# A two-layer decoder on eight cores: six tiles of the attention output quantised in the last steps, context weights loaded in the stage, squares of keys summed on POOL

## The chip, the cores and the metric

The kernel runs on 8 cores of one Trainium2 chip, one launch, all cores with the same program. Each core computes 128 rows of the output. The time is that of the slowest core, in microseconds of device time; the median of three runs of the kernel before is 438.79 us (438.11 to 438.82). A core has TensorE (PE; its weight loads are shown as PEld), VectorE (DVE), ScalarE (ACT), GpSimd (POOL), and SyncE (SP), whose queue issues all transfers here.

## The reference

A decoder of two layers, x of 4 x 256 rows with 256 columns, context of 4 x 256 rows with 128 columns:

```python
x = x + _L0_attn_ref(ln(x), w_q, w_k, w_v, w_o)       # 16 heads of 16, causal; _bitlinear before and after
x = x + _L0_xattn_ref(ctx, ln(x), ...)                # state-space scan over ctx, gated by silu(ln(x))
x = x + _L0_ffn_ref(ln(x), c_fc, c_proj)              # ternary weights, relu^2 quantised to 8 bits
x = x + _L1_attn_ref(ln(x), ...)
x = x + _L1_xattn_ref(ln(x), ctx, Wq, Wk, Wv, Wo, gq, gk)   # 16 heads of 128, q and k with an rms norm
x = x + _L1_ffn_ref(ln(x), ...)                       # 8 of 32 experts
def _bitlinear(x, w):
    sw = 1.0 / clip(mean(abs(w)), 1e-05)
    wq = clip(round(w * sw), -1, 1) / sw
    sx = 127.0 / clip(max(abs(x), axis=-1), 1e-05)
    xq = clip(round(x * sx), -128, 127) / sx
    return xq @ wq.T
step(state, (d, b, c, u)): state = state * exp(d * A) + d * u * b;  y = sum(state * c)   # 16 states
```

## The kernel before

A core holds all 1,024 tokens of its view as 8 tiles of 128 rows in SBUF (X, XN; ATT is XN reused), computes layer 0 for all of them, and from layer 1's attention on only its own 128 rows. Each engine's program is written out by hand in its own block; they meet only by semaphores (`ev(name)`), and each engine takes its instructions in the order of the code. SP's queue is in order too.

*Ahead of the mixed stage* (0 to about 66 us): layer norm, quantising (`quantise`, line 986), convolution and projections of the context, queries and keys, the values, and DT, the softplus of the time step (DVE lines 1067 to 1084), DTU = DT * U. Queries and keys are split into a high and a low part; SP writes them to memory (`parts_out`, line 374) and reads them back stacked (`stacks`, line 351).

*The mixed stage* (66 to 238 us) is a loop of 32 steps m. Step m takes half the tokens for one of 16 states: POOL makes the scan's inputs (`scan_inputs`, line 522, two steps ahead) and adds the product into Y (`sum_states`, line 535), ACT makes the decays of the next step (`decay`, line 679), DVE scans and multiplies (`scan`, `read_out`). Beside it run 32 pairs of attention heads: PE makes the scores of a pair, DVE takes their maxima (`maxima`, line 1086) some steps before ACT takes the exponentials (`exponentials`). For each group of four pairs the maxima are turned into rows in three goes (`max_parts(g, 0..2)` on ACT, `max_rows` on PE); the step where that is done is the turnover. `attention_out` (DVE, line 1117) normalises two pairs into ATT. Tables at the top say which pairs fall into which step. In spare time ACT makes ternary weights for the feed-forward part (`ternary`, whose count is `ffn_w`).

*Behind it:* SP loads the context weights WKV (`get("wkv", WKV)`, lines 410 and 411) once all scores are done; PE takes the first eighth of keys and values (`context(0)`), DVE quantises all of ATT, PE transposes it (`transpose_xq`), and takes the output projection (`wo_mm`), which DVE adds to X (line 1148). Then come the seven other pieces of `context(u)`, where ACT copies values and keys (KRAW) and squares the keys head by head with a running sum (line 775), the gating of Y, a layer norm, and the feed-forward loop over 8 tiles (DVE lines 1199 to 1225, ACT 812 to 835, POOL 574 to 592). POOL takes the power -1/2 for layer norms (`roots`) and multiplies the keys by their norms `rk` (line 588), which DVE computes ahead of the loop (`root`, line 1198). The rest, layer 1, has some 115 us, mostly of PE.

## Time and profile before

| what | us |
|---|---|
| median of three runs | 438.79 |
| profiled execution, its own time | 439.57 |
| its span, slowest core (2) | 437.9 |
| span of the other cores | 427.8 to 437.4 |
| busy in the span: PE, DVE, ACT, POOL | 343.8, 307.0, 230.6, 220.2 |

The spans lie within the execution's own time. All durations below are of core 2 of this one execution. Busy time is an average over stages with different limits: DVE is busy 70% of the span, but 19.48 of the 20 us from 100 on; POOL 50%, but 19.80 there, and nothing from 325 on. An idle time in brackets names the instruction whose end ended it, as far as semaphores show. The granted clock of PE is given as a share of its full 2.4 GHz.

### The profile page before, as it was taken

Reading aid. Unit: us, or ns where it says so; the run is one execution under the profiler, and the core shown is the slowest. Engines: PE = TensorE matmul, PEld = TensorE weight load, DVE = VectorE, ACT = ScalarE, POOL = GpSimd, SP = SyncE. Lnnn points to the kernel's source line nnn. Section 1 sums busy time; section 2 is a strip of 40 time slices with the busy share of each in tenths; the row PEclk is TensorE's granted clock in tenths of the full one; section 3 lists DMA queues with packets and bytes.
Section 4 is the critical chain, followed back from the end, with each engine's and each line's share of the span. In section 5 each row is a group of like instructions: output and inputs, shape, how many; then the busy total and the mean of one; then the engine's idle time right before and its main releaser. Section 6 shows DMA issues by size and latency. Waiting matters only on the chain. (4 is left out here: it accounts for less than half of the span.)

```text
span 437.9 us, 5705 instructions; the slowest of 8 cores (427.8 to 437.9 us)
## 1 busy us (share of the span) xinstructions
PE 343.8 (79%) x1959; PEld 228.1 (52%) x1959; DVE 307.0 (70%) x562; ACT 230.6 (53%) x484; POOL 220.2 (50%) x170
## 2 busy tenths in 40 slices
PE   5998713797778878778675577889688998999997
PEld 2443312455445445445342234568467877896665
DVE  1989988589998989999936476799964213734322
ACT  2557912256665656575542167899544434662221
POOL 7560969959999898999943001057500000000000
PEclk9789955579997989899869596999998979899999
DMA  8903476323433434254004202200379322000000
GB/s 207 295 4 100 150 215 163 124 64 109 130 110 91 113 92 133 80 125 127 9 1 103 88 1 88 105 1 1 135 276 310 145 90 103 1 0 0 2 0 12
DMA packets 16270, 42.74 MB, mean 98 GB/s; under 512 B 2505, under 2 KB 7634, under 8 KB 14962
## 3 DMA queue, kind: packets, MB, share of 16 engines
q1 hardware_dynamic: 16242, 42.39, 31.6%
q8 instruction: 15, 0.25, 0.2%
q14 instruction: 13, 0.11, 0.1%
HBM read 37.99 MB, written 4.39 MB: 97 GB/s over the span
## 5 line engine op out<-in xcount | busy, mean ns | idle before, releaser
L540 POOL TENSOR_TENSOR Y<-Y,PROD 128x1024 f32<-128x1024 f32 x32 | 75.5, 2360 | 20.5 <-DVE PROD L1111 20.4
L1103 DVE TENSOR_TENSOR_SCAN DA<-decays,scan_mem 128x1024 f32<-128x1024 f32 x32 | 73.0, 2280 | 5.4 <-issue 3.0
L530 POOL TENSOR_TENSOR scan_mem<-DTU,QTC 128x1024 f32<-128x1024 f32 x32 | 75.6, 2364 | 1.2 <-DVE DTU L1084 1.2
L569 POOL TENSOR_TENSOR ny<-nv,halves_down 128x4 f32<-128x4 f32 (+1 forms) x8 | 7.2, 900 | 119.0 <-DVE nv L971 118.9
L685 ACT ACTIVATE decays<-UD,A 128x510 f32<-128x510 f32 x64 | 41.4, 678 | 35.8 <-DVE DA L1103 29.9
L1349 PE MATMUL bank<-PRT,ATTN 128*17 128x256 f32 (+1 forms) x256 | 28.4, 342 | 23.6 <-ACT PRT L707 13.3
L1349 PE MATMUL bank<-KST,QST 128*128 128x128 f32 (+1 forms) x128 | 30.8, 356 | 18.6 <-DVE MX L1095 12.8
L1111 DVE TENSOR_TENSOR PROD<-DA,bank 128x1024 f32<-128x1024 f32 x32 | 39.1, 1221 | 2.9
L1349 PEld LDWEIGHTS bank<-KST,QST 128*128 128x128 f32 x128 | 23.8, 231 | 26.8 <-DVE MX L1095 13.4
L1349 PEld LDWEIGHTS bank<-PRT,ATTN 128*17 128x17 f32 x256 | 12.0, 98 | 39.4 <-ACT PRT L707 33.6
L1349 PE MATMUL bank<-QST,KST 128*128 128x512 f32 x64 | 29.5, 461 | 0.0
L1092 DVE TENSOR_REDUCE MX<-bank 128x2 f32<-128x512 f32 x32 | 21.9, 685 | 7.5 <-PE bank L1349 7.5
L705 ACT ACTIVATE PRT<-bank 128x512 f32<-128x512 f32 x32 | 18.8, 588 | 11.1 <-PE bank L1349 10.6
L1349 PE MATMUL bank<-MR,SEL 128*128 128x128 bf16 (+1 forms) x128 | 22.7, 262 | 0.0
L697 ACT ACTIVATE MR<-bank 24x256 bf16<-24x256 f32 x24 | 9.0, 374 | 25.6 <-PE bank L1349 25.6
L1349 PE MATMUL bank<-BC,SEL 128*128 128x512 bf16 x32 | 13.3, 416 | 10.3 <-DVE PROD L1111 8.9
L1349 PE MATMUL bank<-causal,identb 128*128 128x256 bf16 x64 | 21.0, 328 | 0.0
L1349 PE MATMUL bank<-identf,MXR 128*24 128x128 f32 x96 | 18.8, 331 | 2.2 <-ACT MR L697 1.7
L1349 PE MATMUL bank<-identb,causal 128*128 128x256 bf16 x64 | 19.4, 302 | 0.0
L962 DVE BATCH_NORM_STATS2 stats<-X 128x6 f32<-128x256 f32 x32 | 11.1, 413 | 9.3 <-DMA X<-x_dram 9.1
L1349 PE MATMUL bank<-CFR,XN 128*128 128x512 f32 x64 | 16.4, 401 | 1.5 <-DVE XN L1178 1.5
L1338 DVE TENSOR_TENSOR PRT<-QTC,bank 128x384 f32<-128x384 f32 x8 | 4.4, 554 | 18.8 <-ACT QTC L925 18.8
(346 smaller groups left out, 866.2 us busy)
## 6 DMA issues: line engine op xcount, KB each, us to landing
QTC<-rows_b SPq DMA_DIRECT2D x16, 512.0 KB, 5.0
QST<-q_parts SPq DMA_DIRECT2D x64, 64.0 KB, 1.9
KST<-k_parts SPq DMA_DIRECT2D x16, 256.0 KB, 3.2
WEA<-we_dram SPq DMA_DIRECT2D x4, 768.0 KB, 8.9
QK<-wkv_dram SPq DMA_DIRECT2D x1, 2048.0 KB, 10.6
WQ<-wq_dram SPq DMA_DIRECT2D x1, 2048.0 KB, 8.2
UD<-wo_dram SPq DMA_DIRECT2D x1, 2048.0 KB, 8.9
X<-x_dram SPq DMA_DIRECT2D x1, 1024.0 KB, 7.4
```

The source lines that it names most:

```text
L530: pool.tensor_tensor(DBU[:, half].rearrange("p (k n) -> p k n", k=KD), DTU[:, :, cs], BROW[:, i % 2, cs].unsqueeze(1).broadcast_to([P, KD, ...
L540: pool.tensor_tensor(ys, ys, PROD[:, m % 2].rearrange("p (k b) l -> p k (b l)", k=KD), ALU.add).then_inc(ev("y_acc"), 1)
L569: pool.tensor_tensor(ny[:, t0:t0 + tiles], nv[:, t0:t0 + tiles], halves_down[:, 0:tiles], ALU.pow).then_inc(ev("root"), 1)
L685: ins = act.activation(DAP[:, 2 * k:2 * k + 2, 1:], DT[:, k, half * 512:half * 512 + 512].rearrange("p (b l) -> p b l", b=2)[:, :, 1:], AC ...
L697: act.activation(MR[PART:PART + 6 * GP, g % 2, :], bank[O_BANK][PART:PART + 6 * GP, 0:S], ACT.Copy).then_inc(ev("mr"), 1)
L705: act.activation(PX[:, s % 2, 0:2 * S], bank[KT0_BANK][:], ACT.Exp).then_inc(ev("exp0"), 1)
L962: ins = dve.bn_stats(stats[:, t, :], X[:, t, :])
L1092: dve.tensor_reduce(MX[:, g % 2, 1, 2 * u:2 * u + 2], bank[1][:].rearrange("p (j k) -> p j k", j=2), AX.X, ALU.max, negate=True)
L1103: dve.tensor_tensor_scan(ST.rearrange("p g l -> p (g l)"), decays[:], DBU[:, m % 2], 0.0, ALU.mult, ALU.add).then_inc(ev("scan"), 1)
L1111: dve.tensor_tensor(PROD[:, m % 2].rearrange("p (k b) l -> p k b l", k=KD), ST.rearrange("p (k b) l -> p k b l", k=KD), bank[C_BANK][:].re ...
L1338: own(dve.tensor_tensor(HE[:, g % 2, :], SG[:, g % 2, :], bank[3 + 2 * (g % 2)][:, 0:GW], ALU.mult))
L1349: return pe.matmul(o, l, r, start=start, stop=stop)
```

## The change

The diff of 629 lines has nine parts.

- SEL, a table that selects rows, is filled by ACT and no longer by POOL. The rounding of the softplus argument T1 and the sign of A go from DVE to ACT, between the two calls of `high_parts`; Y is first filled by ACT. DTU's second row of channels is made in two halves, and POOL's first scan input waits only for the first.
- SP writes queries of a batch before keys of all but batch 0; stacks 0 and 1 come before the keys of batch 1. The four memsets for the second pair of stacks stand ahead of POOL's loop.
- `MAXIMA_AT` replaces the rule by which steps 0 to 2 take two pairs each: pairs 0 and 1 go ahead of step 0 (pair 1 in two other banks), and one pair to each step but step 3.
- In a turnover ACT's decays come after one go of `max_parts` in place of two, and the third go after the exponentials.
- Tiles 0 to 5 of ATT (batches 0 to 2) are quantised in the last steps: their levels on DVE in step 29, the scaling on ACT in step 30, the integers on DVE before the last `attention_out`. The last three `attention_out` move by a scan. Only tiles 6 and 7 remain behind the stage, with transposes and copies of their own.
- WKV lies in two places and is loaded in two halves, one at SP's loop index 12, one when all ternary weights are made. `context(0)` comes behind the output projection.
- ACT squares four heads' keys at once from the bank, and POOL adds them up in three instructions to sums of eight (`squares`); DVE's last sum and the root of the norms stand behind tile 2 of the feed-forward loop.
- POOL's products of keys and norms come with tiles 3 to 7, two each with the last three.
- `ternary` keeps its 16 pieces, in a few other steps, until step 27.

```diff
+MAXIMA_AT = [[2], [3], [4], [5, 6], [7]] + [[m + LEAD - OFF] if m + LEAD - OFF < NPAIR else [] for m in range(5, 2 * NS)]
+EARLY, LAST = range(6), range(6, 8)
...
+SCORE_BANKS = ((1, 0), (KT1_BANK, KT0_BANK))
...
         KTC = QK[:].rearrange("p a k n -> p (a k n)").rearrange("p (h s) -> p h s", h=XH)
         WO = UD[:].rearrange("p a k n -> p (a k n)").rearrange("p (h n) -> p h n", h=XH)
...
+            def queries_out(b):
                 if b % 2 == 0:
...
                 split_out(b, 1, KT, 1)
 
-            parts_out(0)
-            parts_out(1)
+            queries_out(0)
+            keys_out(0)
+            queries_out(1)
             sp.wait_ge(ev("parts0"), 16 * 6)
             sp.wait_ge(ev("zero"), 1)
             stacks(0)
             stacks(1)
-            parts_out(2)
-            parts_out(3)
+            queries_out(2)
+            queries_out(3)
+            for b in range(1, B):
+                keys_out(b)
             b_row(2)
-            sp.wait_ge(ev("parts0"), 16 * 12)
...
             stacks(3)
+            sp.wait_ge(ev("k_parts"), 16 * 12)
             for s in range(0, 2 * NS, 2):
                 if 2 < s // 2 + 2 < NS:
                     b_row(s // 2 + 2)
                 v = (s - OFF) // 2 + 4
                 if 4 <= v < NPAIR // 2:
                     stacks(v)
-
-            sp.wait_ge(ev("st_mm"), 2 * NPAIR)
-            get("wkv", WKV)
+                if s == 12:
...
-            pool.tensor_scalar(SEL[:], comb[:].unsqueeze(2).broadcast_to([P, 2 * NS, P]), 1.0, 1.0, ALU.mult, ALU.mult
-                               ).then_inc(ev("sel"), 1)
...
             pool.tensor_tensor(DTU[:, 0, half], DT[:, 0, half], U[:, 0, half], ALU.mult).then_inc(ev("dt_ready"), 1)
+            pool.wait_ge(ev("dt_first"), 1)
+            scan_inputs(0)
             pool.wait_ge(ev("dt_ready"), 2)
-            scan_inputs(0)
             scan_inputs(1)
...
-            for k in range(KD):
-                own(pool.tensor_scalar(Y[:, k, :], U[:, k, :], pch[:, k, TAPS + 1:TAPS + 2], 1.0, ALU.mult, ALU.mult))
+            pool.wait_ge(ev("dbu"), 2)
+            pool.wait_ge(ev("q_parts"), 16 * 6)
+            own(pool.memset(QSR[2][64:, 0].bitcast(F32), 0.0))
+            own(pool.memset(QSR[3][64:, 0].bitcast(F32), 0.0))
+            own(pool.memset(QSR[2][0:64, 1].bitcast(F32), 0.0))
+            pool.memset(QSR[3][0:64, 1].bitcast(F32), 0.0).then_inc(ev("zero"), 1)
+
+            pool.wait_ge(ev("zero"), 2)
...
                                    ).then_inc(ev("root"), 1)
 
-            for n in range(4):
-                roots(n + 1, n % 2 * 4, 4)
+            def squares(u):
+
+                pool.wait_ge(ev("ck_out"), u + 1)
+                sq = sqj[:, u % 2].rearrange("p (h d) -> p h d", h=4)
+                own(pool.tensor_tensor(sq[:, :, 0:64], sq[:, :, 0:64], sq[:, :, 64:128], ALU.add))
+                own(pool.tensor_tensor(sq[:, :, 0:32], sq[:, :, 0:32], sq[:, :, 32:64], ALU.add))
+                pool.tensor_tensor(KSUM[:, 4 * u:4 * u + 4], sq[:, :, 0:16], sq[:, :, 16:32], ALU.add
+                                   ).then_inc(ev("ssk"), 1)
+
+            roots(1, 0, 4)
+            squares(0)
+            roots(2, 4, 4)
+            squares(1)
+            squares(2)
+            squares(3)
+            roots(3, 0, 4)
+            roots(4, 4, 4)
+            for u in range(4, 8):
+                squares(u)
...
-                pool.wait_ge(ev("rk"), 1)
-                t, q = i // 4, i % 4
-                keys = KRAW[t][:, q * 512:q * 512 + 512].rearrange("p (h d) -> p h d", h=4)
-                norms = rk[:, t * XH + 4 * q:t * XH + 4 * q + 4].unsqueeze(2).broadcast_to([P, 4, XD])
-                pool.tensor_tensor(keys, keys, norms, ALU.mult).then_inc(ev("kn"), 1)
+                if i == 3:
+                    pool.wait_ge(ev("rk"), 1)
+                for n in ((), (), (), (0,), (1,), (2, 3), (4, 5), (6, 7))[i]:
+                    t, q = n // 4, n % 4
+                    keys = KRAW[t][:, q * 512:q * 512 + 512].rearrange("p (h d) -> p h d", h=4)
+                    norms = rk[:, t * XH + 4 * q:t * XH + 4 * q + 4].unsqueeze(2).broadcast_to([P, 4, XD])
+                    pool.tensor_tensor(keys, keys, norms, ALU.mult).then_inc(ev("kn"), 1)
...
+            act.wait_ge(ev("sel"), 1)
+            act.activation(SEL[:], comb[:].unsqueeze(2).broadcast_to([P, 2 * NS, P]), ACT.Copy).then_inc(ev("sel"), 1)
...
+            act.wait_ge(ev("pre_exp"), 1)
+            act.activation(T1, T2, ACT.Identity, bias=onesf[:, 0:1]).then_inc(ev("rounded"), 1)
             high_parts(1)
...
                     if turnover:
                         max_parts(g, 0)
-                        max_parts(g, 1)
                     elif s >= 2 and s % 2 == 0:
...
                     if turnover:
-                        max_parts(g, 2)
+                        max_parts(g, 1)
                     if s >= 0:
                         for kt in range(2):
                             exponentials(s, kt)
-                if m >= 4 and m % 4 != 1 and done < 16:
+                    if turnover:
+                        max_parts(g, 2)
+                if m == 30:
+                    act.wait_ge(ev("scales"), 3)
+                    for t in EARLY:
+                        act.activation(ATT[:, t, :], ATT[:, t, :], ACT.Identity, scale=sx[:, t:t + 1],
+                                       bias=magic[:, 0:1]).then_inc(ev("rounded"), 1)
+                if m >= 4 and (m % 4 > 1 or m in (4, 8, 12, 16)) and done < 16:
...
-                act.activation(KRAW[t][:, q * 512:q * 512 + 512], bank[CONTEXT_BANKS[u % 2][0]][:], ACT.Copy
-                               ).then_inc(ev("ck_out"), 1)
-                act.wait_ge(ev("ck_out"), u + 1)
-                for j in range(4):
-                    h = 4 * q + j
-                    ins = act.activation(sqj[:, j % 2, j // 2 * XD:(j // 2 + 1) * XD], KRAW[t][:, h * XD:(h + 1) * XD],
-                                         ACT.Square, accum_out=ssk[:, t * XH + h:t * XH + h + 1])
-                ins.then_inc(ev("ssk"), 1)
-                act.wait_ge(ev("ssk"), u + 1)
+                act.activation(KRAW[t][:, q * 512:q * 512 + 512], bank[CONTEXT_BANKS[u % 2][0]][:], ACT.Copy)
+                if u >= 2:
+                    act.wait_ge(ev("ssk"), u - 1)
+                act.activation(sqj[:, u % 2], bank[CONTEXT_BANKS[u % 2][0]][:], ACT.Square).then_inc(ev("ck_out"), 1)
 
...
+            for k in range(KD):
+                act.wait_ge(ev("xq_t"), 3 + k)
+                act.activation(XQT[:, k, 0:6 * P], bank[k][:].bitcast(BF16)[:, 0:6 * P], ACT.Copy
+                               ).then_inc(ev("xqt"), 1)
+            act.wait_ge(ev("xq_t"), 5)
+            act.activation(XQT[:, 0, 6 * P:], bank[2][:].bitcast(BF16)[:, 6 * P:], ACT.Copy).then_inc(ev("xqt"), 1)
...
+            def levels(src, tiles):
+
+                ts = slice(tiles[0], tiles[-1] + 1)
+                own(dve.tensor_reduce(am[:, ts], src[:, ts], AX.X, ALU.max, apply_absolute_value=True))
...
+                return dve.tensor_scalar(si[:, ts], am[:, ts], 1.0 / 127.0, None, ALU.mult)
+
+            def integers(src, tiles):
+
+                for t in tiles:
+                    dve.tensor_scalar(XQ[:, t, :], src[:, t, :], MAGIC, 127.0, ALU.subtract, ALU.min
+                                      ).then_inc(ev("xq"), 1)
...
-            dve.wait_ge(ev("dt_exp"), 1)
-            dve.tensor_scalar(T1, T2, 1.0, 1.0, ALU.add, ALU.subtract).then_inc(ev("dt_round"), 1)
-            dve.wait_ge(ev("a_exp"), 1)
...
+            dve.wait_ge(ev("rounded"), 1)
             for k in range(KD):
-                ins = dve.tensor_tensor(T1[:, k], T2[:, k], T1[:, k], ALU.subtract)
+                ins = dve.scalar_tensor_tensor(T1[:, k], T1[:, k], 1.0, T2[:, k], ALU.subtract, ALU.subtract)
...
-            dve.tensor_tensor(DTU[:, 1], DT[:, 1], U[:, 1], ALU.mult).then_inc(ev("dt_ready"), 1)
+            dve.tensor_tensor(DTU[:, 1, half], DT[:, 1, half], U[:, 1, half], ALU.mult).then_inc(ev("dt_first"), 1)
+            half = slice(TOK // 2, TOK)
+            dve.tensor_tensor(DTU[:, 1, half], DT[:, 1, half], U[:, 1, half], ALU.mult).then_inc(ev("dt_ready"), 1)
...
+            for n in range(2):
+                maxima(n)
             for m in range(2 * NS):
                 scan(m)
+                if m >= 30:
+                    attention_out(m - 17)
                 read_out(m)
-                for n in (range(2 * m, 2 * m + 2) if m < 3 else (m + LEAD - OFF,)):
-                    if n < NPAIR:
-                        maxima(n)
-                for s in PAIRS_AT[m]:
-                    if s >= 2 and s % 2 == 0:
-                        attention_out(s // 2 - 1)
+                if m == 29:
+                    dve.wait_ge(ev("on0"), 12)
+                    levels(ATT, EARLY).then_inc(ev("scales"), 1)
+                for n in MAXIMA_AT[m]:
+                    maxima(n)
+                if m <= 28:
+                    for s in PAIRS_AT[m]:
+                        if s >= 2 and s % 2 == 0:
+                            attention_out(s // 2 - 1)
+            dve.wait_ge(ev("rounded"), 1 + len(EARLY))
+            integers(ATT, EARLY)
             attention_out(NPAIR // 2 - 1)
 
             dve.wait_ge(ev("on0"), NPAIR // 2)
-            quantise(ATT)
+            quantise(ATT, LAST)
             own(dve.tensor_scalar(co[:], si[:], swi[:, 3:4], None, ALU.mult))
-            xqt_high(4)
...
+                if i == 2:
+                    dve.wait_ge(ev("ssk"), 8)
+                    own(dve.tensor_reduce(ssk[:], KSUM, AX.X, ALU.add))
+                    root(ssk[:], 1.0, 2 * XH, "rk", rk[:])
...
+            for n in range(2):
+                scores(n)
...
-            pe.wait_ge(load["wkv"], whole["wkv"])
-            context(0)
+            pe.wait_ge(ev("mx"), NPAIR)
+            transpose_xq(T, EARLY, 0)
             pe.wait_ge(ev("exp0"), 2 * NPAIR)
-            keep_clock(5, 2)
-            transpose_xq(T)
             keep_clock(4, 2)
             pe.wait_ge(ev("xqt"), 4)
+            pe.wait_ge(ev("on0"), NPAIR // 2)
+            pe.wait_ge(ev("cm"), CREDIT + 32)
             for i in range(4):
+                if i == 3:
+                    transpose_xq(T, LAST, 2)
+                    pe.wait_ge(ev("xqt"), 6)
...
+            pe.wait_ge(load["wkv"], whole["wkv"])
+            context(0)
             for u in range(1, 4):
```

How the order moves on DVE at the start of the stage. Before: T1's rounding (DA is T1's place), DT's sums (UD), the products DTU, the first scan (DA<-decays,scan_mem), its read-out (PROD), two pairs of maxima (MX).

```order
L1067 TENSOR_SCALAR DA<-PROD 128x2048
L1069 TENSOR_SCALAR A<-A 128x32
L1072 TENSOR_TENSOR DA<-PROD,DA 128x1024 x2
L1076 TENSOR_TENSOR UD<-UD,DA 128x1024 x2
L1080 TENSOR_TENSOR UD<-UD,Y 128x1024 x2
L1083 TENSOR_TENSOR DTU<-UD 128x512
L1084 TENSOR_TENSOR DTU<-UD 128x1024
L1103 SCALAR_TENSOR_TENSOR DA<-decays,scan_mem 128x1024
L1111 TENSOR_TENSOR PROD<-DA,bank 128x1024
L1092 TENSOR_REDUCE MX<-bank 128x2
L1095 TENSOR_REDUCE MX<-bank 128x2
```

Now the same place:

```order
L1120 SCALAR_TENSOR_TENSOR DA<-DA,PROD 128x1024 x2
L1124 TENSOR_TENSOR UD<-UD,DA 128x1024 x2
L1128 TENSOR_TENSOR UD<-UD,Y 128x1024 x2
L1131 TENSOR_TENSOR DTU<-UD 128x512
L1132 TENSOR_TENSOR DTU<-UD 128x512
L1134 TENSOR_TENSOR DTU<-UD 128x512
L1143 TENSOR_REDUCE MX<-bank 128x2
L1146 TENSOR_REDUCE MX<-bank 128x2
L1143 TENSOR_REDUCE MX<-bank 128x2
L1146 TENSOR_REDUCE MX<-bank 128x2
L1154 SCALAR_TENSOR_TENSOR DA<-decays,scan_mem 128x1024
L1162 TENSOR_TENSOR PROD<-DA,bank 128x1024
```

The two small instructions at the top are gone, the second DTU instruction is two, and two pairs of maxima (four reductions) stand ahead of the first scan.

ACT in a turnover, here that of the last group; MXR and MR are the maxima on their way, decays the next step's, PRT the exponentials. Before:

```order
L694 ACTIVATE MXR<-MX 128x48
L697 ACTIVATE MR<-bank 24x256 x2
L685 ACTIVATE decays<-UD,A 128x2x255 x2
L697 ACTIVATE MR<-bank 24x256
L705 ACTIVATE PRT<-bank 128x512
L707 ACTIVATE PRT<-bank 128x256
```

Now:

```order
L729 ACTIVATE MXR<-MX 128x48
L732 ACTIVATE MR<-bank 24x256
L720 ACTIVATE decays<-UD,A 128x2x255 x2
L732 ACTIVATE MR<-bank 24x256
L740 ACTIVATE PRT<-bank 128x512
L742 ACTIVATE PRT<-bank 128x256
L732 ACTIVATE MR<-bank 24x256
```

The decays have moved up by one MR and the third MR down behind the exponentials.

DVE at the end of the stage, from scan 31 on; rden and XN are `attention_out`, am to si the levels, XNT the integers. Before:

```order
L1103 SCALAR_TENSOR_TENSOR DA<-decays,scan_mem 128x1024
L1111 TENSOR_TENSOR PROD<-DA,bank 128x1024
L1122 RECIPROCAL rden<-bank 128x8
L1123 TENSOR_TENSOR XN<-bank,rden 128x2x64
L988 TENSOR_REDUCE am<-XN 128x8
L989 TENSOR_SCALAR am<-am 128x8
L990 RECIPROCAL sx<-am 128x8
L991 TENSOR_SCALAR sx<-sx 128x8
L992 TENSOR_SCALAR si<-am 128x8
L994 TENSOR_SCALAR XN<-XN,sx 128x256 x8
L997 TENSOR_SCALAR XNT<-XN 128x256 x8
```

Now, from scan 30 on:

```order
L1154 SCALAR_TENSOR_TENSOR DA<-decays,scan_mem 128x1024
L1173 RECIPROCAL rden<-bank 128x8
L1174 TENSOR_TENSOR XN<-bank,rden 128x2x64
L1162 TENSOR_TENSOR PROD<-DA,bank 128x1024
L1154 SCALAR_TENSOR_TENSOR DA<-decays,scan_mem 128x1024
L1173 RECIPROCAL rden<-bank 128x8
L1174 TENSOR_TENSOR XN<-bank,rden 128x2x64
L1162 TENSOR_TENSOR PROD<-DA,bank 128x1024
L1041 TENSOR_SCALAR XNT<-XN 128x256 x6
L1173 RECIPROCAL rden<-bank 128x8
L1174 TENSOR_TENSOR XN<-bank,rden 128x2x64
L1032 TENSOR_REDUCE am<-XN 128x2
```

Each of the last scans now has an `attention_out` between it and its read-out, the integers of six tiles stand ahead of the last one, and the reduction behind it takes two tiles in place of eight.

## Rows read from the trace of the kernel before

**Rows 1.** Page, shares by engine of the chain that ended last.

```profile
PE 27%; DVE 8%; ACT 8%; DMA 2%; issue 2%; POOL 1%; ACTq 0%; DVEq 0%
```

**Rows 2.** Same chain in order of time: start us, us, what.

```profile
235.41 10.59 DMA QK<-wkv_dram
246.04 3.80 PE decays L1349 x4
...
251.04 1.29 ACT sqj L775 x8
```

**Rows 3.** Timeline of PE behind the stage.

```profile
255.19 1.88 PE L1349 MATMUL bank<-QK,CTXP 128*128 128x512 f32 x4
```

**Rows 4.** Window of the stage: us, busy PE, PEld, DVE, ACT, POOL (count), clock, DMA share, GB/s.

```profile
100.00:120.00 20.00, 15.17 (x123) 10.08 (x121) 19.48 (x22) 12.79 (x26) 19.80 (x10) 1.00 0.41 109
```

**Rows 5.** Timeline of ACT before the stage.

```profile
41.26 1.91 ACT L655 ACTIVATE PROD<-DA 128x2048 f32<-128x2048 f32 x1
...
45.28 1.14 ACT L662 ACTIVATE XN<-QK 128x512 fp32r<-128x512 f32 x2
```

**Rows 6.** Timeline of DVE before the stage.

```profile
49.81 3.42 DVE L1072 TENSOR_TENSOR DA<-PROD,DA 128x1024 f32<-128x1024 f32 x2
```

**Rows 7.** Timeline of DVE, start of the stage.

```profile
61.62 2.28 DVE L1084 TENSOR_TENSOR DTU<-UD 128x1024 f32<-128x1024 f32 x1
66.36 2.29 DVE L1103 TENSOR_TENSOR_SCAN DA<-decays,scan_mem 128x1024 f32<-128x1024 f32 x1 [2.45 <-POOL scan_mem L530]
...
72.01 0.69 DVE L1092 TENSOR_REDUCE MX<-bank 128x2 f32<-128x512 f32 x1 [1.12 <-PE bank L1349]
...
85.76 0.69 DVE L1092 TENSOR_REDUCE MX<-bank 128x2 f32<-128x512 f32 x1 [2.64 <-PE bank L1349]
...
94.08 2.28 DVE L1103 TENSOR_TENSOR_SCAN DA<-decays,scan_mem 128x1024 f32<-128x1024 f32 x1
```

**Rows 8.** Timeline of PE, first scores of the stage.

```profile
60.12 0.80 PE L1349 MATMUL bank<-KST,QST 128*128 128x256 f32 x2 [5.81 <-DMA KST<-k_parts]
```

**Rows 9.** Timeline of DVE, the step behind a turnover.

```profile
142.04 2.29 DVE L1103 TENSOR_TENSOR_SCAN DA<-decays,scan_mem 128x1024 f32<-128x1024 f32 x1 [1.02 <-issue]
```

**Rows 10.** Timeline of ACT, the same turnover.

```profile
140.68 1.28 ACT L685 ACTIVATE decays<-UD,A 128x510 f32<-128x510 f32 x2
```

**Rows 11.** What DVE waited for in front of all scans (L1103).

```profile
  issue: 3.0, 4
```

**Rows 12.** Timeline of DVE, end of the stage and after.

```profile
214.99 2.28 DVE L1103 TENSOR_TENSOR_SCAN DA<-decays,scan_mem 128x1024 f32<-128x1024 f32 x1
...
225.20 0.21 DVE L1122 RECIPROCAL rden<-bank 128x8 f32<-128x8 f32 x1 [6.62 <-PE bank L1519]
...
238.36 2.29 DVE L988 TENSOR_REDUCE am<-XN 128x8 f32<-128x2048 f32 x1
...
243.76 1.71 DVE L997 TENSOR_SCALAR XNT<-XN 128x256 bf16<-128x256 f32 x8
...
254.08 1.66 DVE L1148 SCALAR_TENSOR_TENSOR X<-bank,co,X 128x256 f32<-128x256 f32 x4 [1.33 <-PE bank L1349]
```

**Rows 13.** Timeline of ACT, copy of context keys.

```profile
250.42 0.59 ACT L770 ACTIVATE QTC<-decays 128x512 f32<-128x512 f32 x1
```

**Rows 14.** Timeline of POOL, feed-forward stage and its end.

```profile
311.11 1.04 POOL L588 TENSOR_TENSOR Y<-Y,rk 128x512 f32<-128x512 f32 x1
312.25 1.02 POOL L569 TENSOR_TENSOR ny<-nv,halves_down 128x4 f32<-128x4 f32 x1
```

**Rows 15.** Timeline of DVE, feed-forward stage.

```profile
282.41 0.18 DVE L948 TENSOR_SCALAR ssk<-ssk 128x32 f32<-128x32 f32 x1
...
284.60 1.22 DVE L1203 TENSOR_REDUCE rm<-UD 128x1 f32<-128x1024 f32 x1
...
290.24 0.75 DVE L1208 TENSOR_SCALAR UD<-UD,rx 128x1024 f32<-128x1024 f32 x1
...
292.79 1.14 DVE L1208 TENSOR_SCALAR UD<-UD,rx 128x1024 f32<-128x1024 f32 x1
```

118 lines of the change are left out of this document (57 added, 61 removed).

## The prediction

> **What bounds the kernel now.** I read the chain of waits first. It covers only the part after 228 us, and there PE is its main engine [rows 1]. In order of time it shows two unusual things at the end of the mixed stage, where attention and the state scan run together: a transfer of the context weights that everything waits for, 10.59 us, and then four matmuls that take 3.80 us [rows 2]. Four of the same take 1.88 us nine us later [rows 3]: TensorE runs at the lower of its two rates, 1.2 GHz for 2.4, behind the wait. Behind them come squares of the keys on ACT. Next I read the windows: in the middle of the stage DVE and POOL are both full (19.48 and 19.80 of 20 us), so each of the 32 steps lasts about 4.7 us on both, and ACT, PE and the DMA have room (12.79, 15.17, share 0.41) [rows 4]. Only idle time of DVE is to be won there. Last I read the engine timelines at the start and the end of the stage, and the feed-forward stage behind it, where DVE and ACT have no gaps. The reader is to see in them where DVE waits, and for whom.
>
> **The change part by part.** Times in brackets of my own are what I expect after the change, on the same clock as the trace.
>
> *Ahead of the stage.* The SEL fill goes from POOL to ACT. POOL waits behind it anyway for the weights' mean, so it gains nothing; ACT does it while it waits for the first weights. At the rate of 1.91 us for 2,048 elements [rows 5] its 4,096 elements take 3.8 us (estimate). I cost it at 0; uncovered it would be 3.8. The rounding of T1 goes to ACT, between the two halves of the high parts: 45.28 + 1.91 + 0.2 = 47.4 [rows 5]. DVE's subtraction starts at 49.81 before [rows 6], and at 47.5 now: 2.3 earlier. Ln moves 2 us back on ACT, but DVE asks for it later. The product DTU of the second channel half, 2.28 us [rows 7], becomes two halves, and POOL's first scan input needs only the first: another 1.1. With a tenth for collisions, the first scan starts at 62.8 in place of 66.36 [rows 7], 3.5 earlier.
>
> *First four steps.* Two pairs of maxima are taken ahead of scan 0. Their scores start at 60.12 [rows 8], and not later now, as the four key transfers of batch 1 stand behind the stacks on the SP queue (they, and those of batches 2 and 3, are then ahead of the third stack, which was issued at 78 and now about 70; it is wanted about 77). The two pairs take 2.0 us, in the time in which DVE waits for POOL's input (2.45 [rows 7]): hidden. From scan 0 to scan 4 it was 94.08 - 66.36 = 27.7. Now two pairs of 1.0 are gone from it, and of the three waits of 1.12 for a bank [rows 7] two, since only step 3 has a double: -4.3. The wait of 2.64 [rows 7] stays: it is the turn of the first group's maxima through ACT and PE, all ahead of the fifth scores. POOL now has four memsets ahead of its first sum, while Y is filled by ACT; its pace costs steps 1 to 3 about 0.7. Sum: -3.5 - 4.3 + 0.7 = **-7.1**. Bounds: 0, if the stacks or the third input are late by all of it, and -8.5.
>
> *Turnovers.* When PE is at its lower rate, ACT's decays stand behind two turns of the maxima and end just when the next scan starts (140.68 + 1.28 against 142.04 with 1.02 of idle) [rows 9, 10]. There are four such waits, 3.0 us together [rows 11]. The decays now stand behind one turn only, and need just the previous scan. I take all: **-3.0** (bounds 0 and -4). What is behind them, the second and third turn, moves by up to 1.3, but values wait for the exponentials anyway.
>
> *End of the stage.* From scan 29 to the first add of the output projection it was 254.08 - 214.99 = 39.1 [rows 12]. Now: (1) to attention output 13, 225.20 - 214.99 = 10.2, less 0.9, as the exponentials are ahead of the third turn: 9.3. DVE does the six-tile maxima (three quarters of 2.29, and four small ones: 2.5) and scan 30 inside its idle 6.62 [rows 12]: hidden. (2) the last three attention outputs, 238.36 - 225.20 = 13.2: 0.7 less, as scan 30 and so decays 31 are early, but ACT's six roundings (about 0.4 each, an estimate from 0.59 for 512 elements [rows 13]) stand ahead of the last exponentials and cost 1.1 of their 2.3, of which another 0.6 is regained behind: 13.0. (3) two tiles in place of eight: a quarter of 2.29, four small ones 0.9, and a quarter of the two passes (1.71 for the second) [rows 12]: 2.5. (4) four transposes, two copies, the last matmuls: 1.8. Together 26.6, so **-12.5**. The load of 10.59 and the slow matmuls of 3.80 [rows 2] leave the path: half the weights load at step 12, half after the last conversion of weights, 1 MB each, at a DMA share of 0.41 [rows 4]. If a row transfer is held up by one, that costs up to 5 (half of 10.59). Below nothing other than that: bounds -15 (quantising all hidden) and -8 (ACT's roundings and the two-tile part cost twice).
>
> *Context.* Squares: before, eight instructions, 1.29 us per piece [rows 2]; now one of 512 elements, like the copy, 0.59 [rows 13], so 0.7 less on ACT per piece; the sums are three POOL instructions, which I put at 1.3 a piece (512 elements take 1.04 [rows 14], so 256, 128 and 64 with their waits). But piece 0, once hidden in front of the projection, is now behind it, and piece 6 has to wait for the POOL sum of piece 4, which stands behind the fourth root. I get 0.4 less, then 0.5 more: **+0.1** (bounds -2 and +3).
>
> *Feed-forward.* The root of the key norms, ten small instructions, 284.60 - 282.41 = 2.2 [rows 15], was taken while the first relu was not ready. It moves behind tile 2, where DVE has no gap, and gains a reduction of 512 elements: 2.2 + 0.65 = 2.85. In return POOL's key products no longer meet tiles 2 and 3: 1.14 against 0.75 [rows 15], twice, -0.8; they come in pairs with tiles 5 to 7 and meet those: +0.5. Sum **+2.6** (bounds 0 and +4). At the end POOL's last product ended when the next layer's root could start (311.11 + 1.04, 312.25 [rows 14]). Now three products of 1.04 more stand in the last three tiles, 3.1, less 1.3 of POOL's idle there: the root, and with it the next layer, **+1.8** (bounds 0 and +4).
>
> Here a rule speaks against the change. DVE's scaling takes 1.14 beside a POOL product and 0.75 without [rows 15]. The Trainium skill, page "SBUF — State Buffer", section "Who interferes with whom", says that a DVE instruction with two SBUF inputs or in a two-port mode and a GpSimd instruction that reads SBUF exclude each other, and the second waits to the other's end. By it each of the 24 new sums on POOL could hold up DVE by its own length, 10 us in all if every one met such an instruction. The trace agrees in kind (0.39 a meeting).
>
> *Sum.* -7.1 - 3.0 - 12.5 + 0.1 + 2.6 + 1.8 = -18.1. The profiled execution took 439.57, 1.7 more than its span of 437.9, and 0.8 more than the median of 438.79. It would take 421.5; on the median that is 438.79 - 18.1 = **420.7**.
>
> **The rivals.**
> (A) The forecast, 420.7.
> (B) The start gives little: after 62.8 the stage waits for the third stack or POOL's inputs instead of PE. For it: POOL is as full as DVE [rows 4] and the third stack now has two more batches of keys in front. Against: it is issued some 8 us earlier all the same. It leaves 3.5 of the 7.1: 424.3.
> (C) The new work behind the stage costs more, the mechanism of that rule: ACT's roundings and POOL's sums, pairs of products and the root meet DVE, and the feed-forward becomes POOL's. For it: DVE and ACT have no gap there, and the meetings [rows 15]. Against: POOL idles most of the time between 238 and 287. The upper bounds (+3, +4, +4 in place of 0.1 + 2.6 + 1.8 = 4.5) give 6.5 more: 427.2.
> (D) Products and root fill gaps after all: 4.4 less, 416.3. For it: ACT, not DVE, may set the pace there. Against: DVE's timeline has no idle from 284 to 312.
> (E) Slower. The feed-forward's end now leaves PE idle longer (1.8 more), and TensorE falls to its lower rate where it carries the chain. PE holds 27% of 437.9 us in the chain [rows 1], 118 us. Four matmuls took 3.80 against 1.88 [rows 2, 3], so each us of matmul costs one more. It decides from 18 us of PE's work at the lower rate; 25 us (the third layer's projections and the attention behind them) would give 446. Against: the gaps of PE were as long before, at that place, without this.
> That the change does not do what it says I leave out: the loads, the levels and the order are in the program.
>
> **How the numbers follow.** A 0.60, B 0.14, C 0.14, D 0.08, E 0.04. Two per mille, 0.9 us, is about what a measurement can tell from no change. A to D are all faster; I give 0.95 to faster, 0.01 to same and 0.04 to slower. For the range I take D less 2.3 for the larger bounds at the start and the end, 414, and C with 1.8 for a late row transfer, 429. E and what lies beyond are left out.
>
> **What would show it.** Right: scan 0 near 62.8 and scan 4 near 87; no idle in front of the scans at turnovers; scan 29 near 205; the first add of the output projection near 231.5, with no wait for the weights; first maxima of the feed-forward about 22.5 earlier than 284.60; its end about 20 earlier, the third layer about 18. Wrong: DVE waiting in the first steps for POOL or a stack (B); DVE instructions of twice their length beside POOL's sums, or POOL without a gap from tile 5 on (C); a granted clock at half after the feed-forward (E).

## The result

The changed kernel took 427.27 us (median of four runs, 426.41 to 428.59), the kernel before 438.81 beside it (438.11 to 441.09): a ratio of 0.9731, 95% interval 0.9683 to 0.9778, so 11.5 us faster. The prediction said 420.7 with a range of 414 to 429. It had the sign and the range, and was 6.6 us too good: 4.9 us in the sum of its steps on core 2 (18.1 forecast, 13.2 measured), and 1.7 because the two profiled executions lie on different sides of their medians. The profiled execution took 426.42; its slowest core is core 2 again, 424.7 us against 437.9, or 13.2 less.

Both traces can be cut at the same events, on every core. "The add" is DVE's first add of the output projection, "the maximum" its first maximum in the feed-forward loop. Distances in us; the forecast is that of the prediction's sum:

| from ... to | before, core 2 | after, core 2 | change | forecast | before, mean of 8 | after, mean of 8 |
|---|---|---|---|---|---|---|
| start, scan 0 | 66.4 | 63.1 | -3.3 | -3.5 | 65.0 | 63.0 |
| scan 0, scan 4 | 27.7 | 22.8 | -4.9 | -3.6 | 27.3 | 23.7 |
| scan 4, scan 29 | 120.9 | 116.7 | -4.2 | -3.0 | 121.0 | 117.0 |
| scan 29, the add | 39.1 | 27.8 | -11.3 | -12.5 | 36.6 | 28.8 |
| the add, the maximum | 30.5 | 34.6 | +4.1 | +0.1 | 30.9 | 33.0 |
| the maximum, POOL's fifth root | 27.6 | 32.5 | +4.9 | +4.4 | 27.6 | 32.7 |
| fifth root, end | 125.6 | 127.1 | +1.5 | 0 | 125.2 | 124.9 |

On core 2 the mixed stage went nearly as forecast, and most of what is missing lies behind it, in the context part. The mean of the cores tells it differently: there the end of the stage gained 7.8 for a forecast of 12.5, the start 2.0 for 3.5, and the context part lost 2.2. Core 0, nearly as slow as core 2 before (437.4 us), gained 7.5 from scan 4 to scan 29 and lost only 1.7 in the context part. So the account below is one of core 2 first. The page of the changed kernel, core 2: busy times, granted clock, and the chain of waits by engine, to be read against [rows 1].

```profile
PE 333.4 (79%) x1941; PEld 226.0 (53%) x1954; DVE 306.2 (72%) x561; ACT 237.6 (56%) x441; POOL 228.8 (54%) x191
PEclk9989955699999999989989996999898798999999
PE 28%; DVE 14%; POOL 4%; ACT 3%; issue 2%; DVEq 0%; ACTq 0%
```

DVE's timeline at the start (start, duration, in brackets the idle time before it and what ended it). Step 4's scan is at 85.92, for 94.08 in [rows 7]; of the waits for scores two are left, 2.63 and 0.78.

```profile
78.69 0.69 DVE L1143 TENSOR_REDUCE MX<-bank 128x2 f32<-128x512 f32 x1 [2.63 <-PE bank L1411]
...
84.98 0.69 DVE L1143 TENSOR_REDUCE MX<-bank 128x2 f32<-128x512 f32 x1 [0.78 <-PE bank L1411]
85.92 2.28 DVE L1154 TENSOR_TENSOR_SCAN DA<-decays,scan_mem 128x1024 f32<-128x1024 f32 x1
```

All idle time ahead of the 32 scans, for the four waits of [rows 11]:

```profile
L1154 DVE TENSOR_TENSOR_SCAN DA<-decays,scan_mem x32: 2278/2280/2291, 63.1 to 215.1; 128x1024 f32<-128x1024 f32 x32
  POOL scan_mem L542: 0.8, 2
```

The end of the stage on DVE, for [rows 12]: scan 29, the six-tile levels, scan 30, the maxima of the last two tiles, the first add.

```profile
202.66 2.28 DVE L1154 TENSOR_TENSOR_SCAN DA<-decays,scan_mem 128x1024 f32<-128x1024 f32 x1
206.17 1.75 DVE L1032 TENSOR_REDUCE am<-XN 128x6 f32<-128x1536 f32 x1
207.95 0.76 DVE L1033 TENSOR_SCALAR am<-am 128x6 f32<-128x6 f32 x1
208.75 0.19 DVE L1034 RECIPROCAL sx<-am 128x6 f32<-128x6 f32 x1
208.97 2.05 DVE L1035 TENSOR_SCALAR sx<-sx 128x6 f32<-128x6 f32 x1
211.06 0.17 DVE L1036 TENSOR_SCALAR si<-am 128x6 f32<-128x6 f32 x1
211.17 2.29 DVE L1154 TENSOR_TENSOR_SCAN DA<-decays,scan_mem 128x1024 f32<-128x1024 f32 x1
...
227.07 0.69 DVE L1032 TENSOR_REDUCE am<-XN 128x2 f32<-128x512 f32 x1
...
230.48 1.65 DVE L1208 SCALAR_TENSOR_TENSOR X<-bank,co,X 128x256 f32<-128x256 f32 x4
```

The levels and scan 30 were to be hidden. They were not: an instruction on six elements a partition took 2.05 us, and the next one, of the same kind and size, 0.17 (211.06), with POOL idle beside it. POOL's timeline beside it shows why this may be: each long one ends 0.03 us behind an instruction of POOL (206.33 + 2.35 = 208.68, 208.64 + 2.35 = 210.99).

```profile
206.33 2.35 POOL L552 TENSOR_TENSOR Y<-Y,PROD 128x1024 f32<-128x1024 f32 x1
208.64 2.35 POOL L542 TENSOR_TENSOR scan_mem<-DTU,QTC 128x1024 f32<-128x1024 f32 x1
```

Now the context part. First ACT, then POOL, PE and DVE, core 2:

```profile
248.80 0.60 ACT L817 ACTIVATE sqj<-decays 128x512 f32<-128x512 f32 x1
...
256.56 0.60 ACT L817 ACTIVATE sqj<-decays 128x512 f32<-128x512 f32 x1 [4.00 <-POOL PRT L589]
257.06 1.08 ACT L846 ACTIVATE XN<-bank 128x512 fp32r<-128x512 f32 x2
263.76 1.27 ACT L864 ACTIVATE UD<-bank,swi 128x512 f32<-128x512 f32 x2 [4.16 <-PE bank L1411]
...
253.90 1.01 POOL L580 TENSOR_TENSOR ny<-nv,halves_down 128x4 f32<-128x4 f32 x1 [4.74 <-DVE nv L1014]
254.87 0.72 POOL L587 TENSOR_TENSOR sqj<-sqj 128x256 f32<-128x256 f32 x1
...
256.21 0.32 POOL L589 TENSOR_TENSOR PRT<-sqj 128x64 f32<-128x64 f32 x1
...
257.21 3.60 PE L1411 MATMUL decays<-identb 128*128 128x512 bf16 x8 [3.18 <-ACT sqj L817]
260.25 3.48 PE L1411 MATMUL bank<-CFR,XN 128*128 128x512 f32 x8
...
257.75 1.29 DVE L1238 TENSOR_TENSOR XN<-bank,XN 128x512 fp32r<-128x512 f32 x2 [3.93 <-ACT XN L846]
```

POOL sits idle 4.74 us in front of the fourth root, while the squares of piece 4 are ready at 249.4 (248.80 + 0.60 on ACT). Their sum stands behind the root. ACT's square of piece 6 needs the buffer and waits 4.00 us; behind it in ACT's queue is the copy `high(2, 0)` (L846), and for that DVE and the first matmuls of the feed-forward wait. PE stands still 3.18 us and then works at its lower rate (1.2 GHz for 2.4): eight matmuls take 3.60. On core 4 the same wait is there and the lower rate is not, and the same eight take 1.90:

```profile
258.38 1.90 PE L1411 MATMUL decays<-identb 128*128 128x512 bf16 x8 [3.54 <-ACT sqj L817]
260.35 2.09 PE L1411 MATMUL bank<-CFR,XN 128*128 128x512 f32 x8
262.48 1.27 ACT L864 ACTIVATE UD<-bank,swi 128x512 f32<-128x512 f32 x2 [1.71 <-PE bank L1411]
```

So eight cores tell the two costs apart. ACT's wait for POOL is in all of them, 3.85 to 4.49 us, and PE's gap, 3.03 to 3.67. From the add to the maximum it is 32.1 us on cores 3, 4, 6 and 7, which kept the full rate; 33.1 and 33.4 on cores 0 and 1, where the eight matmuls took 3.20 and 2.33; 34.5 and 34.6 on cores 5 and 2. The lower rate costs up to 2.4 on top of the wait. The windows (PE, PEld, DVE, ACT, POOL busy, then granted clock, DMA share, GB/s) show it, core 2 and then core 4, and once more behind the feed-forward, where core 2's transposes of the keys fall into it (fifth root to end: 127.1 us against 124.0 on core 4):

```profile
258.00:262.00 4.00, 4.00 (x11) 2.20 (x10) 3.26 (x7) 1.61 (x4) 3.13 (x7) 0.50 0.00 0
300.00:304.00 4.00, 4.00 (x18) 3.34 (x18) 3.90 (x15) 2.37 (x4) 1.01 (x1) 0.57 0.97 412
...
258.00:262.00 4.00, 3.55 (x15) 2.12 (x16) 3.08 (x6) 2.78 (x6) 3.61 (x8) 1.00 0.00 0
300.00:304.00 4.00, 2.67 (x20) 2.02 (x19) 3.93 (x15) 3.37 (x6) 1.01 (x1) 1.00 0.82 323
```

Last the feed-forward loop. The root of the key norms takes DVE from 273.93 to 277.35 in a loop without gaps, 3.4 us (forecast 2.85), and at the end POOL has no gap, and holds up DVE:

```profile
273.93 0.68 DVE L1272 TENSOR_REDUCE ssk<-PRT 128x32 f32<-128x512 f32 x1
...
277.35 1.21 DVE L1261 TENSOR_REDUCE rm<-UD 128x1 f32<-128x1024 f32 x1
294.62 1.02 DVE L1014 TENSOR_SCALAR nv<-mv 128x4 f32<-128x4 f32 x1
298.64 0.48 DVE L1286 SCALAR_TENSOR_TENSOR X<-decays,co,X 128x256 f32<-128x256 f32 x1 [2.62 <-POOL ny L580]
...
294.58 1.04 POOL L609 TENSOR_SCALAR DTU<-UD 128x1024 bf16<-128x1024 f32 x1
295.59 2.03 POOL L618 TENSOR_TENSOR Y<-Y,rk 128x512 f32<-128x512 f32 x2
297.59 1.02 POOL L580 TENSOR_TENSOR ny<-nv,halves_down 128x4 f32<-128x4 f32 x1
```

### The profile page after: what moved, and what is told of

Its sections match the earlier page's. It is cut to its first block, busy times and chain, and to the rows that moved or that the text cites. A ratio compares the mean times of both kernels' runs of the same rounds, so it can differ in the third digit from the quotient of the medians.

```text
span 424.7 us, 5657 instructions; the slowest of 8 cores (420.6 to 424.7 us)
## 1 busy us (share of the span) xinstructions
PE 333.4 (79%) x1941; PEld 226.0 (53%) x1954; DVE 306.2 (72%) x561; ACT 237.6 (56%) x441; POOL 228.8 (54%) x191
## 4 chain that ended last, share of the span: by engine, by line
PE 28%; DVE 14%; POOL 4%; ACT 3%; issue 2%; DVEq 0%; ACTq 0%
PE bank L1411 20%; PE decays L1411 4%; DVE rm L1261 2%; DVE stats L1005 1%; PE bank L1739 1%; POOL ny L580 1%; POOL Y L618 1%; PE decays L1780 1%; DVE DA L1223 1%; DVE X L1208 1%; DVE UD L1266 1%; POOL DTU L609 1%; ACT XN L802 1%; PE bank L1870 1%; PE bank L1679 1%
## 5 line engine op out<-in xcount | busy, mean ns | idle before, releaser
L1411 PE MATMUL bank<-PRT,ATTN 128*17 128x256 f32 (+1 forms) x256 | 28.8, 346 | 29.3 <-DVE XN L1174 18.9
L1162 DVE TENSOR_TENSOR PROD<-DA,bank 128x1024 f32<-128x1024 f32 x32 | 39.1, 1222 | 3.3 <-PE bank L1411 0.6
L1411 PE MATMUL bank<-KST,QST 128*128 128x128 f32 (+1 forms) x128 | 29.3, 345 | 10.9 <-DMA KST<-k_parts 5.8
L1411 PEld LDWEIGHTS bank<-PRT,ATTN 128*17 128x17 f32 x256 | 12.6, 99 | 38.7 <-ACT PRT L742 28.5
L1411 PEld LDWEIGHTS bank<-KST,QST 128*128 128x128 f32 x128 | 22.8, 222 | 18.6 <-issue 17.5
L1411 PE MATMUL bank<-QST,KST 128*128 128x512 f32 x64 | 27.8, 434 | 0.0
L1411 PE MATMUL bank<-MR,SEL 128*128 128x128 bf16 (+1 forms) x128 | 21.8, 253 | 0.0
L1411 PE MATMUL bank<-identf,MXR 128*24 128x128 f32 x96 | 17.4, 313 | 4.4 <-ACT MR L732 3.7
L1411 PE MATMUL bank<-CFR,XN 128*128 128x512 f32 x64 | 17.8, 425 | 0.0
L1411 PE MATMUL bank<-BC,SEL 128*128 128x512 bf16 x20 | 8.5, 423 | 10.7 <-DVE PROD L1162 10.7
L1411 PE MATMUL bank<-identb 128*128 128x512 bf16 x50 | 14.3, 437 | 2.3 <-POOL identb L467 2.3
```

Of the source, the lines that this page charges most:

```text
L1162: dve.tensor_tensor(PROD[:, m % 2].rearrange("p (k b) l -> p k b l", k=KD), ST.rearrange("p (k b) l -> p k b l", k=KD), bank[C_BANK][:].re ...
L1411: return pe.matmul(o, l, r, start=start, stop=stop)
```

## The experiments

They ran on three other chips: e1, e2, "e3 both" and e4 on one; the changed kernel again, "e3 again", e5 and e7 on a second; e6, e8, e9 and e10 on a third. On all three TensorE's granted clock was lower in most cores from layer 1 on (140 us from the fifth root to the end, for 125), so no whole time is compared with the first chip's. The kernel before took 455.9 on the first of the three, 455.7 on the second, 457.0 and 456.0 on the third, so times may be set side by side with care. The changed kernel's six runs went from 438.5 to 446.1, so a difference of 1 to 3 us from its median is not shown by itself. The argument rests on the distances of the table above, each from one profiled execution, as means of eight cores. Where an edit doesn't touch a part, its distance spreads by chance: 28.2 to 28.8 from scan 29 to the add, 32.8 to 33.6 from there to the maximum, 116.9 to 117.5 from scan 4 to 29, and 61.7 to 65.0 to scan 0. Times are medians of five to eleven runs.

| kernel | us | to scan 0 | 0 to 4 | 4 to 29 | 29 to add | add to maximum | maximum to root 5 |
|---|---|---|---|---|---|---|---|
| changed, again | 442.6 | 62.9 | 23.0 | 117.0 | 28.2 | 33.3 | 32.6 |
| e1 POOL's order | 438.8 | 61.7 | 23.1 | 117.0 | 28.6 | 30.4 | 32.5 |
| e2 root first | 439.3 | 62.0 | 23.2 | 116.9 | 28.4 | 33.8 | 29.2 |
| e3 both | 436.9 | 62.0 | 23.3 | 117.0 | 28.3 | 31.5 | 29.2 |
| e3 again | 438.6 | 62.5 | 23.3 | 117.1 | 28.7 | 31.4 | 28.1 |
| e4 squares on ACT | 439.1 | 62.5 | 23.6 | 117.5 | 28.5 | 33.0 | 28.8 |
| e5 pairs back | 443.8 | 62.3 | 26.0 | 117.2 | 27.7 | 33.3 | 32.5 |
| e6 turnover back | 445.5 | 64.8 | 24.0 | 120.0 | 28.7 | 32.8 | 32.5 |
| e7 tiles back | 444.5 | 63.3 | 23.6 | 116.9 | 30.7 | 33.6 | 32.8 |
| e8 load back | 442.0 | 63.7 | 23.7 | 117.1 | 27.9 | 33.2 | 32.5 |
| e9 shorter levels | 435.9 | 65.0 | 23.7 | 117.2 | 26.1 | 31.6 | 29.2 |
| e10 on before, context(0) later | 453.9 | 64.8 | 27.2 | 120.7 | 33.6 | 34.1 | 29.2 |

Where the root stands ahead of the loop, a lower clock also goes with a longer last column: within the profiled execution of "e3 again" it is 27.6 to 27.8 on cores 2 to 7, and 29.2 on cores 0 and 1.

**The changed kernel again.**

> The changed kernel itself, as the measure for the others of this call. On its first chip: 427.3, ratio 0.973; means over the cores of the distance from the first output-projection add to the first maximum of the feed-forward loop 33.0, from there to the fifth root 32.7. The same distances are expected wherever TensorE has its full clock.

Measured: 33.3 and 32.6. Both means carry over to another chip within 0.3 us; they are the base of what follows.

**e1, POOL's order.**

```diff
             roots(3, 0, 4)
+            squares(4)
+            squares(5)
             roots(4, 4, 4)
-            for u in range(4, 8):
-                squares(u)
+            squares(6)
+            squares(7)
```

> Only POOL's order behind the mixed stage is changed: the sums of pieces 4 and 5 stand ahead of the fourth root, where they stood behind it. Theory A (the order): ACT's wait of 4.00 us for the sum of piece 4, PE's gap of 3.18 us and its lower clock behind the gap go, the first maximum of the feed-forward loop comes 4 to 5 us earlier than 265.06, and the time falls by 3 to 5 us from 427.3, to about 423 (ratio to the kernel before about 0.964). Theory B (the sums slow DVE by sharing its way to memory): the sums are all still there, the context part stays about 4 us too long, time 426 to 427.5 (0.971 to 0.974). Theory C (the root of the keys in the loop and POOL's pairs of products are what costs): the first maximum comes earlier, but the end of the loop does not, 426 to 427.5.

Measured: 438.8 us, 3.9 below the changed kernel's 442.6 on the other chip; ratio to the kernel before 0.9612 (0.9546 to 0.9678). The add to the maximum went from 33.3 to 30.4, the other parts stayed within their spread, apart from an earlier scan 0 (61.7), which spreads most. ACT no longer waits there, and DVE's subtraction follows the fourth root at once (core 2's ACT, core 4's DVE):

```profile
252.61 0.60 ACT L819 ACTIVATE sqj<-decays 128x512 f32<-128x512 f32 x1
253.09 1.11 ACT L848 ACTIVATE XN<-bank 128x512 fp32r<-128x512 f32 x2
...
253.71 1.29 DVE L1240 TENSOR_TENSOR XN<-bank,XN 128x512 fp32r<-128x512 f32 x2 [1.13 <-POOL ny L580]
```

Theory A holds for this part: the sums are all still on POOL, so it was their place. What theory B had in mind is in the trace too, and e1 keeps it. Core 2 of e1:

```profile
235.39 0.68 DVE L1217 SCALAR_TENSOR_TENSOR nt<-mv,ny 128x4 f32<-128x4 f32 x1 [1.15 <-POOL ny L580]
...
241.44 3.40 DVE L1225 TENSOR_TENSOR DA<-Y,PROD 128x512 f32<-128x512 f32 x4
```

Without the sums on POOL (e4) the first takes 0.16 and the four products 4 x 0.69. So the sums lengthen DVE's work here by some 1.7 us (0.52 twice and 0.64, added up), and the order alone won 2.9 with all of that still in place.

**e2, the root ahead of the loop.** DVE's reduction and root of the key norms move from behind tile 2 to ahead of the loop; POOL multiplies piece i with tile i.

> Only the place of the keys' root is changed: its reduction and root stand ahead of the feed-forward loop again (DVE waited there 3.81 us, ahead of the first maximum at 265.06, and the last sum was done at 261.45), and POOL multiplies one piece of keys per tile. Theory A: the root fits into that wait, the first maximum stays within 0.5 us of 265.06, and the 3.4 us in DVE's loop and the pairs of 2.0 to 2.5 us on POOL go; the part from the first maximum to the end shortens by 1 to 2.5 us, time about 425.5 (0.969). Theory B: no change, 427. Theory C: the root and the pairs are the whole miss, the time falls by 3 to 4.5 us, to 423.5 (0.965).

Measured: 439.3 us, 3.3 below the changed kernel. From the maximum to the fifth root it went from 32.6 to 29.2, while the maximum came 0.5 later. Theory A said 1 to 2.5, so the root and the pairs cost more than it held; theory C is right for the loop, but not for the whole, as e1 had won as much elsewhere.

**e3, both.**

> Both edits: POOL's order and the root ahead of the loop. Theory A: with the order mended the first matrix product of the loop comes some 5 us earlier, so that the root of 3.4 us no longer lies in a wait and delays the first maximum by up to 2.5 us; the two gains don't add up: time 421.5 to 424 (0.960 to 0.966), near that of the order alone. Theory B: 426 to 427. Theory C: gains of 5 us or more, all from the loop, 421.

> POOL's order mended and the keys' root ahead of the loop, against the changed kernel on one chip. Theory A (both the order and the root's place cost): 33.0 falls to 31.4 and 32.7 to 29.2 or less, so the time is 4.5 to 6 us below that of the changed kernel. Theory C (only the root's place): 3 us below. Theory B (the sums disturb DVE whatever their order): at most 1.5 us below.

Measured: 436.9, with a ratio of 0.9611 (0.9538 to 0.9684) to the kernel before, and on the changed kernel's chip 438.6 for its 442.6, 4.0 us less, where theory A said 4.5 to 6. Theory A's "not quite additive" is there: the root, no longer in a wait, puts the maximum at 31.4 or 31.5 for 30.4, and the loop wins 3.3 or more. On the cores that kept a mean clock of 0.875 or more the median span is 415.3 us (28 spans of "e3 again") against 423.3 (32 spans of the changed kernel on its first chip; 423.4 for 6 on the same chip as "e3 again"). So this version beats both kernels. Theory B is out as the main cause of the miss.

**e4, squares on ACT.** Eight accumulating squares a piece on ACT again, nothing summed on POOL, the root ahead of the loop.

> The squares of the keys are back on ACT with a running sum for each head, POOL sums nothing, the root stands ahead of the loop and POOL multiplies one piece per tile, as in the kernel before; all other parts of the change are kept. Theory A: no wait of ACT for POOL, so the distance from the first output-projection add to the first maximum is that of before (30.5 us, against 34.6 after), and the loop is as before: time 421.5 to 424 (0.960 to 0.966), no worse than the order alone by more than 1 us. Theory B: the distance is 30.5 as well, and DVE's products with the gate are back at 2.67 us for four, where they took 3.41; the kernel is then the only one of the four to win 4 us. Theory C: the same gain, but it shows from the first maximum to the end.

Measured: 439.1 us, but 33.0 from the add to the maximum, where 30.5 was expected by all. The likely reason is that with piece 0 behind the projection ACT's 1.29 us of squares [rows 2] in each piece are on the path: DVE waits 3.68 us for ACT's copy, core 4:

```profile
260.63 1.29 DVE L1239 TENSOR_TENSOR XN<-bank,XN 128x512 fp32r<-128x512 f32 x2 [3.68 <-ACT XN L847]
```

Against "e3 both" on the same chip (31.5), which differs only in this, the sums on POOL win 1.5 us. They were worth making; their order spoilt them.

**e5, the pairs back.**

```diff
-MAXIMA_AT = [[2], [3], [4], [5, 6], [7]] + ...
+MAXIMA_AT = [[0, 1], [2, 3], [4, 5], [6], [7]] + ...
...
-            for n in range(2):
-                maxima(n)
...
-            for n in range(2):
-                scores(n)
```

> Only the pairs of maxima are put back: two pairs in each of steps 0, 1 and 2, none ahead of scan 0; the earlier start and the later parts are kept. Theory of the forecast: from scan 0 to scan 4 it takes 27.3 again where it takes 23.7, so the time is 3 to 4 us above that of the changed kernel. Rival: POOL is the engine that is full in these steps, and the two waits only move: less than 1.5 us above.

Measured: scan 0 to scan 4 26.0 for 23.0, time +1.2 us. The step of the forecast is right in place and about in size (3.0). The time moved less than the 3 to 4 us expected; part may be regained at the end of the stage (27.7 for 28.2), but that is close to the spread, as the 1.2 is, so this stays open.

**e6, the turnover back.**

> Only ACT's order at a turnover is put back: two goes of max_parts ahead of the decays and the third behind them, ahead of the exponentials. The rest of the change is kept. Theory of the forecast: DVE waits again in front of a scan at the turnovers, and from scan 4 to scan 29 it takes 120 to 121 us in place of 117.0; time 3 to 4 us above the changed kernel. Rival: with the early start POOL's own pace (4.7 us a step) sets these steps, and ACT's order no longer matters: under 1 us.

Measured: scan 4 to scan 29 120.0 for 117.0, and 445.5 us, 2.9 above the changed kernel on the other chip. The forecast's 3.0 is confirmed, the rival is out.

**e7, the tiles back.** All eight tiles stand behind the last attention output; PE's `keep_clock(5, 2)`, matmuls that only keep it busy, is back too.

> All eight tiles are quantised behind the last attention output again (maxima, scaling, integers, sixteen transposes, two copies); the early load of the context weights and the later place of their first products are kept. From scan 29 to the first add it took 36.7 on the mean of the cores in the kernel before and 28.8 in the changed one. Theory D: half of this gain is the load that is out of the way and half the tiles: the distance is 33 and the time 4 to 5 us above that of the changed kernel. Theory E: the tiles are all of it, as the load was hidden on most cores behind the quantising: 36 to 37, time 7 to 8 us above. Theory F: the load is nearly all of it, since the six early tiles put their work in front of the last exponentials: 30 or less, time within 1.5 us.

Measured: 30.7 for 28.2, time +1.9. That is nearer to theory F than to D: six early tiles are worth 2.5 us, where theory D said 4 to 5. What speaks for a reason is in the changed kernel: the early levels put 5.0 us in front of scan 30 (206.17 to 211.17 above), and ACT's six roundings are in its chain of waits (start, duration, what), in front of the last exponentials:

```profile
220.96 2.94 ACT XN L802 x6
223.90 0.48 ACT PRT L740
```

**e8, the load back at the end.**

```diff
-                if s == 12:
-                    sp.dma_start(WKV[1], a["wkv"][:, 1]).then_inc(load["wkv"], 16)
...
+            sp.wait_ge(ev("st_mm"), 2 * NPAIR)
             sp.wait_ge(ev("ffn_w"), 16)
-            sp.dma_start(WKV[0], a["wkv"][:, 0]).then_inc(load["wkv"], 16)
+            for w in range(2):
+                sp.dma_start(WKV[w], a["wkv"][:, w]).then_inc(load["wkv"], 16)
```

> Only the load of the context weights is put back to the end of the stage (both halves behind the last scores of the pairs, one behind the other); context(0) stays behind the output projection. Theory G (it is the place of context(0) in PE's order that took the load off the path, not the early load): the load ends near 225 to 229, ahead of PE's first use near 231, from scan 29 to the first add it stays 28.3 and the time within 1 us of the changed kernel. Theory H (the early load itself is what counts): context(0) waits for the load, the distance from the first add to the first maximum grows from 33 by 3 us or more.

Measured: 27.9 and 33.2, time 442.0: nothing lost. Theory G. Once `context(0)` stands behind the projection, the load has time behind the last scores, and loading early gains nothing. The other half, the early load with `context(0)` in its old place, was not run.

**e9, levels in two small instructions, on e3.**

```diff
-                own(dve.tensor_scalar(am[:, ts], am[:, ts], EPS, None, ALU.max))
-                own(dve.reciprocal(sx[:, ts], am[:, ts]))
-                own(dve.tensor_scalar(sx[:, ts], sx[:, ts], 127.0, None, ALU.mult))
-                return dve.tensor_scalar(si[:, ts], am[:, ts], 1.0 / 127.0, None, ALU.mult)
+                own(dve.tensor_scalar(si[:, ts], am[:, ts], EPS, 1.0 / 127.0, ALU.max, ALU.mult))
+                return dve.reciprocal(sx[:, ts], si[:, ts])
```

> On top of the kernel with POOL's order mended and the root ahead of the loop: levels() takes the limit and the division by 127 in one instruction and the reciprocal of that, two instructions of small tiles in place of four. In the changed kernel two of the four, of six elements a partition, took 0.76 and 2.05 us at 207.95 and 208.97, against 0.17 elsewhere, and each ended 0.03 us behind an instruction of POOL (208.68 and 210.99). Theory P (such an instruction of DVE cannot run beside one of POOL's and waits for its end): only the first is left that can be held, the second is a reciprocal, which was not held (0.19); from the end of the maxima to scan 30 it takes 1.0 in place of 3.2, scan 31 and the end of the stage come up to 2.2 earlier, time 1 to 2 us below the kernel without it. Rival Q (the 2.05 is a wait for data or a semaphore that the records don't show): the time moves to the instruction that is left, and nothing is gained.

Measured: 26.1 for 28.5, 2.4 us, and the lowest median, 435.9 (1.1 and 2.8 us below the two of e3, which ran on the other chips). Core 4, DVE and then POOL: the instruction that is left still ends just behind POOL's (208.33 + 2.35 = 210.68), the reciprocal runs beside POOL's next one without a wait, and scan 30 follows at 210.86.

```profile
208.17 1.75 DVE L1034 TENSOR_REDUCE am<-XN 128x6 f32<-128x1536 f32 x1
209.95 0.76 DVE L1035 TENSOR_SCALAR si<-am 128x6 f32<-128x6 f32 x1
210.75 0.19 DVE L1036 RECIPROCAL sx<-si 128x6 f32<-128x6 f32 x1
210.86 2.29 DVE L1154 TENSOR_TENSOR_SCAN DA<-decays,scan_mem 128x1024 f32<-128x1024 f32 x1
...
208.33 2.35 POOL L552 TENSOR_TENSOR Y<-Y,PROD 128x1024 f32<-128x1024 f32 x1
210.65 2.35 POOL L542 TENSOR_TENSOR scan_mem<-DTU,QTC 128x1024 f32<-128x1024 f32 x1
```

Theory P holds, Q is out.

**e10, one part alone on the kernel before.** Only `context(0)` and the wait for its weights move behind the output projection, on PE and on ACT.

> One part alone, on the kernel before: PE's wait for the context weights and its products context(0) stand behind the output projection, on ACT behind the copy of the transposed integers; the load itself, the eight tiles behind the stage and everything else are as before. Theory G (the place in PE's order is what mattered at the end of the stage): from scan 29 to the first add it takes 31 to 33.5 in place of 36.7 on the mean of the cores; the distance from there to the first maximum grows by 1 to 2 us from 30.8, since one piece more is behind the first add; the time falls by 2 to 4 us, a ratio of 0.991 to 0.996. Theory H (the load's time is what counts, wherever PE waits for it): from scan 29 to the first add plus from there to the first maximum stays at 67.5, ratio 0.998 to 1.002.

Measured: 33.6 us from scan 29 to the add, for 36.6, and 34.1 from there to the maximum, for 30.9; ratio 0.996 (0.9933 to 0.9986). The add comes 3.0 us earlier, near what theory G said, but all of it is given back behind it (67.8 in sum for 67.5), as H said, where piece 0 with its squares now stands in front of ACT's gating. The time is 0.4% lower all the same, at the edge of G's range and outside H's. The trace of before is from the first chip, with its higher clock, so where that 0.4% lies stays open.

## Why the prediction was right or wrong, step by step

*Ahead of the stage.* Right on core 2, -3.3 for -3.5, but with luck. The mean of the cores won only 2.0: core 2 started 1.4 later than the mean in the profile of before, and the step took one core's start for the kernel's.

*First four steps.* Right in kind, -3.6 on the mean of the cores and -4.9 on core 2, for -3.6. e5 undoes it: 3.0. Of the two waits for scores that were to go, one stayed in part (0.78).

*Turnovers.* Right in kind: -4.2 on core 2 and -4.0 on the mean for -3.0; undoing it (e6) costs 3.0. The four waits became none. The cores before ranged from 117.0 to 124.2 us in this part, and range from 116.7 to 117.9 now.

*End of the stage.* -11.3 for -12.5 on core 2. Its four terms came as 10.7, 13.7, 2.7 and 0.7 for 9.3, 13.0, 2.5 and 1.8. The first is the mis-sized one: "hidden" for levels and scan 30 missed the holds by POOL (e9: 2.4 us). In the second ACT's six roundings took 2.94 for 2.3. The last was too large by 1.1, which hid part of this. On the mean the step is -7.8 only, since there the stage's end took 36.6 before and not 39.1: of all steps this one was furthest off for the mean of the cores. And the early load, which the step names as what takes the transfer off the path, was not needed for it: the later place of its first user was enough (e8). Of the 7.8 the tiles are 2.5 (e7), and the later place gave 3.0 on the kernel before (e10), where it was given back in the context part; the rest was not taken apart.

*Context.* This step failed, +4.1 for +0.1 on core 2, and by its second term. "0.4 less" is about what e1 shows, 30.45 for 30.86, its meetings of DVE and POOL included. "0.5 more", for piece 6 behind the fourth root, was mis-sized. The wait costs 2.9 with all that comes of it (33.3 to 30.4 on the mean). About 1.7 of it is the wait alone, 32.1 on the cores with full rate for e1's 30.45; as e1's cores had a clock of 0.81 to 0.91 there, it may be more. I had named the wait and its place, but priced it by what POOL adds, not by what is queued behind the waiting instruction: ACT's copy `high(2, 0)`, and behind that DVE's subtraction and the whole feed-forward. It could also be read off the trace of before that DVE's variance, for which the root waits, comes late there (POOL waited 4.75 us for it in that trace, 4.74 now). On cores 2 and 5 the lower rate came behind PE's gap, 2.4 more, and on core 2 the two make up the miss (1.7 + 2.4 = 4.1); no term was there for it. With the gap gone, no core of e1 was granted less than 0.81 in the last 12 us ahead of the maximum, where core 2 of the changed kernel had 0.50 for 4 us. The sums themselves took 1.6 us a piece for the estimated 1.3.

*Feed-forward and its end.* Right in sum, +4.9 for +4.4 (2.6 and 1.8), though the root took 3.4 for 2.85. e2 gives it back: 3.3 at the lower clock; on the cores of "e3 again" with the higher clock the part takes 27.6 to 27.8 again, so about 5.0.

*The end.* +1.5 on core 2, where the sum had nothing: core 2 fell to the lower rate again there (0.57 from 300 to 304), as did core 5, and took 127.1, for 124.0 on core 4; the mean hardly moved (-0.3).

*Rivals.* C's time, 427.2, is the measured one, and its signs came (POOL without a gap at the loop's end, instructions of DVE held beside POOL's sums), but the number is in part luck: it put 11 us on the context and the feed-forward, where core 2 lost 9.0 (4.1 and 4.9), and the rest lies in other steps. Its mechanism was only half the truth. The context's part was mainly an order in a queue (e1); the loop's was C's. Meetings of DVE and POOL do cost: some 1.7 us of longer instructions in the context part, which the step's +0.1 had no term for and which the shorter squares on ACT outweighed, and 2.4 at the levels (e9), where the new work was on DVE and not on POOL. By the Trainium skill, page "SBUF — State Buffer", section "Who interferes with whom", a DVE instruction in a two-port mode, which a `tensor_scalar` can enter, and a GpSimd instruction exclude each other, and the one that comes second waits for the whole of the first. Here the trace and e9 agree, 0.76 and 2.05 us for 0.17. The forecast's case A and rival B are out. E came in small: the lower rate did carry the chain in two short stretches of core 2.

*From core to kernel.* The traces' slowest core gained 13.2 and the mean of the cores 10.5, the medians of runs 11.5: the profiled runs were 0.8 above the median before and 0.9 below it after. A sum on one core's trace is exact to that at best.

## What to carry to other kernels

When a new wait is put in an in-order queue, price it by when the last thing queued behind it was due, not by the work it waits for; and put a short job of a helper engine ahead of an instruction for which it will idle anyway. An early load gained nothing here once its first user stood later in its queue; try moving the user first. Look at all cores of a profile before taking one core's start or end as the size of a gain.

## What the runs showed of the hardware

Not expected in this size: a DVE instruction of six elements a partition took 2.05 us beside a POOL instruction of 2.35, and its end followed POOL's by 0.03 us, where its like took 0.17 with POOL idle (on all eight cores: 2.04 to 2.06 and 0.17); a scalar_tensor_tensor of four elements took 0.68 beside POOL's first sum of squares, which ended at 236.00, twice in the execution, and 0.16 in the kernel before and in e4, where no such sum runs. A reciprocal of six elements and the reductions ran beside POOL without it (0.19 and 1.75).

```profile
235.27 0.73 POOL L587 TENSOR_TENSOR sqj<-sqj 128x256 f32<-128x256 f32 x1
235.34 0.68 DVE L1215 SCALAR_TENSOR_TENSOR nt<-mv,ny 128x4 f32<-128x4 f32 x1 [1.15 <-POOL ny L580]
```

The lower rate of TensorE is a matter of one core and one moment: with a gap of PE of much the same length ahead of them (3.18 and 3.54 us), the same eight matmuls took 3.60 us on core 2 and 1.90 on core 4 of one execution. The gap on core 4 was the longer one. Cores 0 and 1 lay between (3.20 and 2.33 us).

The clock of the last part differed between the sessions: from the fifth root to 420 us core 4 of the changed kernel had 0.96 of the full clock on the first chip, and 0.79 on the second, where core 2 still had 0.92. The kernel before took about 438 us in one run on the third of the later chips and 452 to 459 in all its others on the three, so this need not be a fixed property of a chip.
